# An attention layer in pairs of heads: VectorE takes the projection out of PSUM ahead of the pair's maxima, and the weight stores go out two pairs later

### What is the reference?

```python
h = _layernorm(x) * (1 + ca) + sa
# layer 0 attention
q, k, v = h @ wq.T, h @ wk.T, h @ wv.T            # 16 heads of 16
q, k = rope(rms(q)), rope(rms(k))
scores = einsum('bhtd,bhsd->bhts', q, k) / 4 + 1
y = einsum('bhts,bhsd->bhtd', softmax(scores), v)
x = x + ga * (y @ wproj.T)                        # the projection
h = _layernorm(x) * (1 + cb) + sb
x = x + gb * ffn0(h)        # ternary weights, hidden size 1024
# layer 1: the same frame, attention with biases and norms, then 8 experts
```

### What was edited?

VectorE's step does the P job's scalar_tensor_tensor first and the two maxima after it. The stores of weight part i move from two steps behind the split to four, its flag reduction from three steps to five. The loads and the split itself keep their steps. In the second attention the layer norm of batch 3 has its statistics, root and normalization two steps later (the first statistic, at 15, moves to 17, the second from 16 to 18).

```diff
-          dict(STAT=(15, 16, 18, 20), AGG=(21,), ROOT=(22,), XN=(25, 27, 29, 31))]
+          dict(STAT=(17, 18, 20, 22), AGG=(23,), ROOT=(24,), XN=(27, 29, 31, 33))]
...
-                    if p - 2 in STAGE_AT:
-                        store_part(STAGE_AT.index(p - 2))
+                    if p - 4 in STAGE_AT:
+                        store_part(STAGE_AT.index(p - 4))
...
-                    if p - 3 in STAGE_AT:
-                        i = STAGE_AT.index(p - 3)
+                    if p - 5 in STAGE_AT:
+                        i = STAGE_AT.index(p - 5)
                         dve.wait_ge(f_low, i + 1)
                         nc.vector.tensor_reduce(f_max[:, i:i + 1], f_lo[:, i % 2, :].bitcast(I32), AX, ALU.max, apply_absolute_value=True
                                                 ).then_inc(f_seen, 1)
-                maximum(2 * p + AHEAD)
-                maximum(2 * p + AHEAD + 1)
                 name, n = jobs.get(p - 1, ("", 0))
                 if name[0:1] == "P":
                     out_of_bank(name, n)
+                maximum(2 * p + AHEAD)
+                maximum(2 * p + AHEAD + 1)
                 name, n = jobs.get(p, ("", 0))
                 if name[0:1] == "H":
                     out_of_bank(name, n)
```

### What does the profiler show before the change?

One profiled execution on the slowest core, in us unless ns is written; L12 is line 12 of the kernel. 1 busy time (PEld: TensorE's weight loads), 2 busy tenths in 40 slices (PEclk: granted clock), 3 DMA queues, 4 the chain that ended last, 5 costly groups with the idle time before them and its releaser, 6 DMA issues. The chain is left out here.

```text
span 2115.6 us, 29755 instructions
## 1 busy us (share of the span) xinstructions
PE 1862.5 (88%) x10573; PEld 764.4 (36%) x10573; DVE 1341.4 (63%) x2591; ACT 1209.5 (57%) x1686; POOL 577.1 (27%) x668
## 2 busy tenths in 40 slices
PE   5789999988879999999899987899999884888887
PEld 3323332322234444444444432223333222444443
DVE  5478888888743553553444525888887854776771
ACT  4378887776742432433333424888888773565563
POOL 5666667671210000000001112111111002344443
PEclk8589999999999999999999996999999995999999
DMA  3344554344360000000010032233333305233210
GB/s 111 60 94 116 135 122 115 101 118 104 101 228 11 11 21 9 13 21 1 22 46 1 21 51 57 44 71 71 69 63 58 54 11 205 80 110 140 70 40 20
DMA packets 111987, 147.93 MB, mean 70 GB/s; under 512 B 11874, under 2 KB 95188, under 8 KB 109780
## 3 DMA queue, kind: packets, MB, share of 16 engines
q1 hardware_dynamic: 111828, 145.77, 25.8%
HBM read 100.34 MB, written 45.14 MB: 69 GB/s over the span
## 5 line engine op out<-in xcount | busy, mean ns | idle before, releaser
L825 DVE TENSOR_REDUCE A_M<-A_SM 128x1 f16<-128x512 f32 x1024 | 653.8, 685 | 183.2 <-PE A_SM L1034 180.9
L585 ACT ACTIVATE A_P<-A_ST 128x1024 f32<-128x1024 f32 x512 | 523.5, 1025 | 128.9 <-PE A_ST L1050 126.4
L1034 PE MATMUL A_SM<-A_KT,A_QS 48*128 48x512 f16 x1024 | 351.9, 400 | 57.8 <-DVE A_M L825 51.5
L1577 PE MATMUL B_PA<-B_Hh,B_wh 128*128 128x512 f16 x1024 | 388.1, 379 | 0.0
L1577 PE MATMUL B_PA<-B_Hl,B_wh 128*128 128x512 f16 x1024 | 388.1, 379 | 0.0
L1496 ACT ACTIVATE B_af<-B_PA,B_sv 128x512 f32<-128x512 f32 x192 | 131.9, 687 | 357.1 <-PE B_PA L1577 356.9
L1050 PE MATMUL A_ST<-A_QS,A_KT 49*128 49x512 f16 x1024 | 302.0, 388 | 0.2
L1067 PE MATMUL A_AV<-A_P,A_V 128*32 128x512 f32 x2048 | 281.2, 613 | 5.3 <-ACT A_P L585 4.8
L1034 PEld LDWEIGHTS A_SM<-A_KT,A_QS 48*128 48x128 f16 x1024 | 82.3, 94 | 434.9 <-DVE A_M L825 376.0
L1540 DVE TENSOR_SCALAR B_Hh<-B_af 128x512 f16<-128x512 f32 x128 | 58.3, 456 | 281.9 <-ACT B_af L1496 281.9
L1291 POOL TENSOR_TENSOR B_hl<-B_hf,B_hh 128x512 f16<-128x512 f32 x14 | 16.2, 1156 | 525.2 <-ACT B_hh L1307 525.2
(11 more groups left out here) (338 smaller groups left out, 3275.1 us busy)
## 6 DMA issues: line engine op xcount, KB each, us to landing
D_w_st<-in_we_dram SPq DMA_DIRECT2D x16, 1024.0 KB, 4.8
qk<-A_tr SPq DMA_DIRECT2D x58, 256.0 KB, 2.4
A_KT<-qk SPq DMA_DIRECT2D x96, 128.0 KB, 4.8
A_QS<-qk SPq DMA_DIRECT2D x96, 128.0 KB, 5.1
A_w_st<-in_w_ffn_dram SPq DMA_DIRECT2D x32, 352.0 KB, 3.6
w_hi<-A_f_hi SPq DMA_DIRECT2D x32, 176.0 KB, 3.6
w_lo<-A_f_lo SPq DMA_DIRECT2D x32, 176.0 KB, 3.8
B_wl<-w_lo SPq DMA_DIRECT2D x1, 5632.0 KB, 23.0
```

The source lines that it names most:

```text
L585: nc.scalar.activation(P[:, st, 2 * pair:2 * pair + 2, :], ST[:, u % 2, :, :], ACT.Exp, scale=1.0 / math.sqrt(HD)).then_inc(exp_s, 1)
L825: nc.vector.tensor_reduce(M[G % 2][:, tt, o:o + 1], SM[:, n % 2, :], AX, ALU.max, negate=True).then_inc(max_s, 1)
L1034: nc.tensor.matmul(SM[:, n % 2, :], QS[b % 2][r, 2 * g + pair, tt * 128:tt * 128 + 128], KT[b % 2][r, 2 * g + pair, :], start=True, stop=T ...
L1577: ins = nc.tensor.matmul(out, a, c, start=start and kt == 0 and n_ == 0, stop=stop and kt == kts[-1] and n_ == len(ops) - 1)
```

### How fast was the old version?

| | |
|---|---|
| median of three | 2118.07 us |
| the profiled execution: time, span | 2117.34 us, 2115.6 us |
| PE busy | 1862.5 us (88%) |
| DVE busy | 1341.4 us (63%) |
| ACT busy | 1209.5 us (57%) |
| POOL busy | 577.1 us (27%) |
| mean granted TensorE clock | 0.945 |
| 260 to 320 us (first attention) | PE 55.92, DVE 50.17, ACT 48.49, POOL 41.68 us, clock 0.97 |
| 320 to 380 us (first attention) | PE 55.79, DVE 50.28, ACT 48.07, POOL 41.97 us, clock 0.97 |
| 1400 to 1460 us (second attention) | PE 56.17, DVE 48.57, ACT 51.17, POOL 9.82 us, clock 1.00 |

### What happened to the run time?

The edit hardly moved the run time (-0.43%).

The changed kernel takes 2105.8 us (median of 8 runs, 2099.99 to 2107.09), the kernel before beside it 2112.93 us (2109.52 to 2121.11): a ratio of 0.9957, 95% interval 0.9941 to 0.9972, which is 9.1 us of 2112.93. The two medians lie 7.1 us apart. The profiled execution took 2099.99 us with a span of 2098.3 us; it was the fastest of the eight, while the profiled execution before (2117.34 us) lay 4.4 us above its median. Their distance of 17.3 us is therefore more than the effect of the change.

A forecast was written before the change was run, and what follows sets the result against it. It took TensorE to bound the first attention. Idle time 10 us, clock 6 us and flag reduction 1 us made about 17 us, less 1 us for the maxima behind P1, giving 2102 us, range 2092 to 2114.

The forecast's parts named there:

- TensorE sets the pace: First attention: TensorE is busy about 56 of 60 us, VectorE 50, ScalarE 48; whatever stops TensorE lengthens the stage.
- the copy of P0: First attention: taken out first, P0 is copied while TensorE makes the next raw and score tiles, about 1 us.
- GpSimd's longer waits for stores: First attention: GpSimd waits for later stores before parts 2 and 3 of a batch, but idles 18 of 60 us; counted nothing.
- the shifted layer norm: Second attention: the shift is worth nothing, because VectorE never waited there.
- The idle time: First attention, TensorE's wait before the MT transposes: eight batches times about 1.3 us saved, 10 us.
- The clock: First attention, behind TensorE's stop: up to 1.8 us back in six or seven batches, half counted, 6 us.
- The cost of moving P1: First attention: 1 us taken off the gain for the maxima behind P1.
- the two raw buffers cover that: First attention: the two maxima move back by 0.74 us, which the two raw buffers were to cover.
- The later flag reduction: Two steps later, it should spare most of VectorE's two waits of 5.2 us for GpSimd; 1 us reaches the end.
- The rival: Later stores delay GpSimd's halves of q and k, stopping TensorE; clock loses 3 us or more a batch; 2130 us; slower: 0.06.

### Why the forecast's direction was right and its size too large

**The main cause.** VectorE works its list in order. It held the finished first half of the output projection, P0, in its PSUM bank behind two maxima whose raw score tiles TensorE had yet to make. TensorE needs that bank for the next job, the transposes of the maxima. The Trainium skill, in "PSUM — Partial Sum Buffer", section "Engine vs sequencer instructions", calls VectorE's queue strict FIFO; the trace agrees, with the P0 move starting only as the two maxima of 1.29 us end. With the move first, each of six waits of TensorE fell from 1.82 us to 0.37 to 0.39. With that reordering alone the kernel took 2106.81 us, a ratio of 0.9959 to the kernel before; with the later stores and flag reductions alone it took 2116.48 us, 1.0003. The whole change gave 0.9957. So the order is the cause.

**What the forecast had right.** It said that TensorE sets the pace in the first attention, that the copy of P0 would run under the next raw and score tiles, and that GpSimd's longer waits for stores would not reach TensorE. GpSimd's waits for the stores of the low half rose from 27.9 to 65.8 us. Taking the stores back to their old steps cut them to 25.8 us and gave 0.9971, not faster. It also said that the shifted layer norm in the second attention is worth nothing: that attention takes 427.0 and 427.1 us, though no run has the shift alone. The time of 2105.8 us lies in the range of 2092 to 2114.

**What it had wrong, term by term.** It subtracted 16 us, and the timed ratio gives 9.1. That is just under the half per cent beyond which it had put most of its chance, 0.68. The terms below are read from one trace of each kernel. The stage in them is the first attention from the first batch's P0 to the last batch's, 388.32 us before and 377.07 after.

- The idle time was put at 10 us, eight batches of 1.3. The traces give 8.7 us, six batches of 1.45. In the seventh batch VectorE has no maxima left in front of P0, and TensorE's wait is 0.59 us with and without the change. The eighth has no such transposes behind P0.
- The clock was put at 6 us, half of what six or seven batches could give at 1.8 us each. In the trace of before, TensorE fell to half clock behind this wait in three of the six batches, where P0 to P1 took 7.14 us and not 5.54: three times 1.6 us, 4.8 us. With the stores and flags moved and the order left alone, five of six batches had it, so the number changes from one kernel or execution to the next.
- The cost of moving P1, the second half of the projection, ahead of its maxima was put at 1 us in all. It is 0.41 us a batch, about 2.5 us over six batches: with P1 left behind the maxima and P0 first, the period fell from 58.95 to 58.54 us and the kernel took 2102.85 us, 0.9939. The intervals of the two ratios overlap, so it is the periods in the traces that show this. The step at fault is "the two raw buffers cover that". They cover P0's delay, as its step has the transposes of the maxima besides, but not P1's, where TensorE gets its raw buffer back late and the next step takes 1.91 us for 1.54. Nothing needs P1's bank until three steps after its job, so the move gained nothing there.
- The later flag reduction was put at 1 us, as it "should spare most of VectorE's two waits of 5.2 us". It spared only the first, of 1.25 us at 158 us. That was worth 2.0 us, as the wait had stopped TensorE for 1.43 us and a half-clock stretch followed. The other, of 4.0 us near the end of the stage, became two of 6.1 us together. What the forecast left out is that the faster stage would run into GpSimd: with the order alone, VectorE waits 1.2 to 1.3 us for the low half at three new places, once in 32 steps, and the later flag reduction keeps these waits away. The stage is 2.24 us shorter in the trace of the whole change than in that of the order alone. The timed ratios, 0.9957 and 0.9959, do not show a difference.

These terms, 8.7 + 4.8 + 2.0 - 2.5, make 13.0 us, and the two traces differ by 11.25 + 2.0 = 13.2 us in the stage and the 70 us ahead of it, where the first flag wait lies. That they meet is partly luck, as clock stretches elsewhere in the stage moved both ways: the changed kernel lost one at 470 to 478 us and had a new one near 505 to 513 us. The timed gain is smaller, 9.1 us with an interval of 5.9 to 12.5. The trace of before is of an execution 4.4 us slower than its median and the trace of the changed kernel of one 5.8 us faster, so the terms of clock above all need not be those of a median execution. Which of them is smaller there stays open.

**The rival.** Later stores that delay GpSimd until TensorE stops for it, with 2130 us, did not come about: GpSimd waited 65.8 us for the stores, and TensorE's waits for VectorE in front of the transposes still fell from 11.5 to 2.8 us.

### What carries over to other kernels?

When an engine's list mixes the emptying of a shared PSUM bank with work that has buffers of its own, ask for each emptying who needs the bank next: put it first where the next job follows at once (P0 here, 1.45 us of TensorE in each of six batches), and leave it behind where nobody waits (P1, which cost 0.41 us a batch). Once a stage runs faster, look at the waits that had been met just in time: here a step came before GpSimd's half was ready, and the later flag reduction took that wait away. Compare two traces by the stretch in which the change acts: these six executions take 1514 to 1526 us behind it, a spread of 12 us, which is more than the timed gain of 9.1 us. And look for every such stretch: the 2.0 us of the later flag reduction lie ahead of the one in which the order acts.

### What did the runs show of the hardware that was not expected?

The same 1.82 us wait of TensorE was followed by a stretch at half clock in three of six batches of one kernel (P0 to P1 in 7.14 us) and by full clock in the others (5.54 us); in another kernel with the same wait it was five of six. In a half-clock stretch eight products with V take 1.94 us instead of 1.06. This one, in the kernel before, came behind a stop of 1.43 us, TensorE in order of time:

```profile
470.26 0.39 PE L1034 MATMUL A_SM<-A_KT,A_QS 48*128 48x512 f16 x1 [1.43 <-DVE A_M L825]
...
475.63 1.94 PE L1067 MATMUL A_AV<-A_P,A_V 128*32 128x512 f32 x8
...
478.43 1.06 PE L1067 MATMUL A_AV<-A_P,A_V 128*32 128x512 f32 x8
```

The Trainium skill, in "TensorE: Matmul & The Clock Gate", section "What's actually happening", lists two states of the clock, 1.2 and 2.4 GHz; the trace agrees, with a granted clock of 0.50 from 472.5 to 477.5 us and 1.00 in whole stretches elsewhere. The changed kernel has the same 1.43 us stop, at 453.68 us, and the clock stayed full behind it.

Shorter stops were followed by half clock too. With the order alone it was one of 1.05 us, behind the late flag reduction (period 60.58 us); behind a like stop of 1.08 us 60 us earlier the clock stayed at 1.00 (59.67 us). In the changed kernel it was one of 0.83 us, where five products with V then took 1.92 us instead of 1.02:

```profile
507.25 0.39 PE L1034 MATMUL A_SM<-A_KT,A_QS 48*128 48x512 f16 x1 [0.83 <-DVE A_M L825]
...
508.65 1.92 PE L1067 MATMUL A_AV<-A_P,A_V 128*32 128x512 f32 x5
```

So what a short stop costs in clock can be counted from a trace of before only as what happened in that execution.
